# Loading the int32 weights as they are, casting them on the vector engine, and moving stores to other queues, in a fused attention and feed-forward layer

### What does this kernel compute?

```python
def attn(x, Wq, bq, Wk, bk, Wv, bv, Wo, bo):          # D=1024, H=16, seg=512, r=4
    Q = x @ Wq + bq; K = x @ Wk + bk; V = x @ Wv + bv
    Qs, Ks, Vs = split(Q), split(K), split(V)         # head h takes positions = h mod r
    scores = einsum('bnshd,bnshd->bnsh', Qs, Ks) * scaling
    probs = softmax(scores, axis=2)
    out = scatter_back(probs[..., None] * Vs)         # zeros elsewhere
    return out @ Wo + bo

def ffn(x, w_gate, w_up, w_down):                     # int32 [3072,1024] x2, [1024,3072]
    gate = x @ (w_gate / 127).T
    up = x @ (w_up / 127).T
    return (silu(gate) * up) @ (w_down / 127).T

x = x + layernorm(attn(layernorm(x), ...))            # x: [32, 2048, 1024] float32
x = x + layernorm(ffn(layernorm(x), ...))
```

### Which lines change?

The gate, up and down rows are now loaded by SyncE as int32, without a cast, into `tfi`, a tile of two slots that lies over the output staging `ostg`; VectorE casts them into the bf16 tiles that TensorE transposes. The stores of the transposed tiles go to the queue of ScalarE. The stores of the four attention parts go to ScalarE too: the first two are issued after the last gate tile, the other two after the last up tile, and GpSimd loads parts 2 and 3 once the first two stores have landed. The `w_down` rows come in thirds of 1024 columns. The first loads from `scr_q` wait for all four of its stores.

```diff
+        ostg_off = nc.sbuf_base
         ostg = E(nc.sbuf_tensor("ostg", [128, 3 * D], F32))
+        tfi = nc.alloc_sbuf_tensor_at("tfi32", [128, 2 * D], I32, offset=ostg_off)
...
             if rr >= 2:
-                P.wait("gpsimd", dstc)
+                P.wait("gpsimd", dstc, 32)
...
-            P.wait("sync", dwq[si])
-            P.op("sync", lambda sy, rr=rr, slot=slot: sy.dma_start(
-                out=scr_q[rr], in_=qkvo[:, slot:slot + 8192]), dstc, 16)
+            def _sq(rr=rr, slot=slot, si=si, dn=None):
+                P.wait("scalar", dwq[si], dn)
+                P.op("scalar", lambda s, rr=rr, slot=slot: s.dma_start(
+                    out=scr_q[rr], in_=qkvo[:, slot:slot + 8192]), dstc, 16)
+            _sq.__defaults__ = (rr, slot, si, dwq[si].n)
+            scrq_stores.append(_sq)
...
-                    P.wait("gpsimd", tc, M.get(("tfT", gi - 2), 0))
-                    P.op("gpsimd", lambda g, s=w_src, hc=hc, nat=nat, sl2=sl2: g.dma_start(
-                        out=nat, in_=s[128 * hc:128 * hc + 128, :]), dtf[sl2], 16)
-                    P.wait("tensor", dtf[sl2])
+                    P.wait("sync", vc, M.get(("tfc", gi - 2), 0))
+                    P.op("sync", lambda sy, s=w_src, hc=hc, sl2=sl2: sy.dma_start(
+                        out=tfi[:, D * sl2:D * sl2 + D],
+                        in_=s[128 * hc:128 * hc + 128, :]), dtf[sl2], 16)
+                    P.wait("vector", dtf[sl2])
+                    P.wait("vector", tc, M.get(("tfT", gi - 2), 0))
+                    P.op("vector", lambda v, nat=nat, sl2=sl2: v.tensor_copy(
+                        nat, tfi[:, D * sl2:D * sl2 + D]), vc)
+                    M[("tfc", gi)] = vc.n
+                    P.wait("tensor", vc, M[("tfc", gi)])
...
-                    P.wait("sync", vc, M[("tfE", gi)])
-                    P.op("sync", lambda sy, scr=w_scr, hc=hc, stg=stg: sy.dma_start(
+                    P.wait("scalar", vc, M[("tfE", gi)])
+                    P.op("scalar", lambda s, scr=w_scr, hc=hc, stg=stg: s.dma_start(
                         out=scr[hc], in_=stg), dst2[sl2], 16)
                     M[(w_key, hc)] = (dst2[sl2], dst2[sl2].n)
+                scrq_stores.pop(0)()
+                scrq_stores.pop(0)()
...
-                P.op("gpsimd", lambda g, dc=dc, nat=nat: g.dma_start(
-                    out=nat, in_=wd_d[128 * dc:128 * dc + 128, :]), dtf[sl2], 16)
-                P.wait("tensor", dtf[sl2])
                 for r in range(3):
+                    gi2 = 2 * HCN + 3 * dc + r
+                    sl3 = gi2 % 2
                     ps = p_tr[r % 2]
+                    P.wait("sync", vc, M.get(("tfc", gi2 - 2), 0))
+                    P.op("sync", lambda sy, dc=dc, r=r, sl3=sl3: sy.dma_start(
+                        out=tfi[:, D * sl3:D * sl3 + D],
+                        in_=wd_d[128 * dc:128 * dc + 128, D * r:D * r + D]),
+                        dtf[sl3], 16)
+                    P.wait("vector", dtf[sl3])
+                    P.wait("vector", tc, M.get(("wdT", dc - 2), 0))
+                    P.op("vector", lambda v, nat=nat, r=r, sl3=sl3: v.tensor_copy(
+                        nat[:, D * r:D * r + D], tfi[:, D * sl3:D * sl3 + D]), vc)
+                    M[("tfc", gi2)] = vc.n
+                    P.wait("tensor", vc, M[("tfc", gi2)])
...
-                P.wait("sync", vc)
-                P.op("sync", lambda sy, dc=dc, stg=stg: sy.dma_start(
+                P.wait("scalar", vc)
+                P.op("scalar", lambda s, dc=dc, stg=stg: s.dma_start(
                     out=scr_d[:, :, 128 * dc:128 * dc + 128].rearrange("h p d -> p h d"),
                     in_=stg.rearrange("p (h d) -> p h d", d=128)), dst2[sl2], 16)
...
                     else:
-                        P.wait("sync", dstc, M[("scrq", 3)])
+                        P.wait("sync", dstc, 64)
```

More of the change, by code:

```diff
@@ L323, in build_nc @@
             M[("tfE", -1)] = vc.n
+        scrq_stores = []
         for rr in range(4):
@@ L380, in build_nc @@
                 stg = h_sb[:, 2 * HID + sl2 * HID: 2 * HID + sl2 * HID + HID]
-                if dc < 2:
-                    P.wait("gpsimd", tc, M.get(("tfT", 2 * HCN - 2 + dc), 0))
-                P.wait("gpsimd", tc, M.get(("wdT", dc - 2), 0))
-                P.op("gpsimd", lambda g, dc=dc, nat=nat: g.dma_start(
-                    out=nat, in_=wd_d[128 * dc:128 * dc + 128, :]), dtf[sl2], 16)
-                P.wait("tensor", dtf[sl2])
                 for r in range(3):
+                    gi2 = 2 * HCN + 3 * dc + r
+                    sl3 = gi2 % 2
                     ps = p_tr[r % 2]
+                    P.wait("sync", vc, M.get(("tfc", gi2 - 2), 0))
[9 more added lines that the diff above has]
+                    P.wait("tensor", vc, M[("tfc", gi2)])
                     P.wait("tensor", vc)
@@ L430, in load_wqk @@
                         P.wait("sync", tc, M[("qkv_mm_done", u * 4 + rr - 2)])
+                        if u == 0:
+                            P.wait("sync", dstc, 64)
                     else:
-                        P.wait("sync", dstc, M[("scrq", 3)])
+                        P.wait("sync", dstc, 64)
                     P.op("sync", lambda sy, rr=rr, slot=slot: sy.dma_start(
```

### What did one profiled run look like?

The page is one execution under the profiler, slowest core; times in us unless marked ns, Lnnn a source line. Parts: engine busy times, 40 slices in busy tenths (PEclk is TensorE's granted clock), DMA queues, the critical chain, the costliest instruction groups (busy, mean ns, idle before and its releaser), DMA issues.

```text
span 3840.3 us, 35657 instructions; the slowest of 8 cores (3813.5 to 3840.3 us)
## 1 busy us (share of the span) xinstructions
PE 2682.0 (70%) x12651; PEld 1275.1 (33%) x12867; DVE 1092.2 (28%) x1924; ACT 804.9 (21%) x1473; POOL 119.2 (3%) x181
## 2 busy tenths in 40 slices
PE   0122579854997469954997469954997569955996
PEld 0122334322443234422443224422443234422442
DVE  1122331234113432234213432244113431244213
ACT  0000331124111331124111331124111331124111
POOL 2110000000000000000000000000000000000000
PEclk9999779976999679976998679976999679976998
DMA  7888212440225202450225202450226202450223
GB/s 146 168 157 159 93 34 88 126 165 28 72 80 189 99 28 77 123 183 28 68 81 192 99 28 77 124 183 28 71 80 190 99 29 76 129 178 28 72 85 129
DMA packets 197134, 392.49 MB, mean 102 GB/s; under 512 B 42808, under 2 KB 55120, under 8 KB 192352
## 3 DMA queue, kind: packets, MB, share of 16 engines
q1 hardware_dynamic: 156608, 295.76, 24.2%
q0 software_dynamic: 31136, 60.88, 8.3%
q10 hardware_dynamic: 9216, 33.56, 2.2%
HBM read 356.57 MB, written 60.82 MB: 109 GB/s over the span
## 4 chain that ended last, share of the span: by engine, by line
PE 60%; DVE 13%; DMA 12%; ACT 8%; issue 5%; POOL 0%; DVEq 0%; ACTq 0%; SPq 0%; another core or an unknown queue 0%; POOLq 0%
PE pg L757 17%; PE pu L763 17%; PE pd L823 16%; DMA ring_d<-scr_d 3%; PE pq L465 3%; DMA x_tm<-x 2%; ACT xh_tm L219 2%; DMA xhB<-wg 2%; ACT t_sb L719 2%; DVE x_tm L527 2%; PE pkv L465 2%; PE ptr L228 2%; DMA xhB<-wu 2%; DMA qkvo<-wo 1%; DVE y_sb L837 1%
## 5 line engine op out<-in xcount | busy, mean ns | idle before, releaser
L757 PE MATMUL pg<-xhB,ring_g 128*128 128x512 bf16 x3008 | 749.8, 391 | 10.9 <-DVE xhB L235 7.6
L823 PE MATMUL pd<-ring_d,h_sb 128*128 128x512 bf16 x3016 | 693.3, 388 | 91.1 <-DMA ring_d<-scr_d 50.9
L763 PE MATMUL pu<-xhB,ring_u 128*128 128x512 bf16 x3008 | 721.6, 380 | 3.5 <-issue 0.2
L779 DVE TENSOR_TENSOR h_sb<-silu_sb,pu 128x512 bf16<-128x512 bf16 x384 | 263.9, 687 | 1095.6 <-ACT silu_sb L774 1095.6
L774 ACT ACTIVATE silu_sb<-pg 128x512 bf16<-128x512 f32 x384 | 229.2, 597 | 1131.6 <-PE pu L763 1085.2
L823 PEld LDWEIGHTS pd<-ring_d,h_sb 128*128 128x128 bf16 x3072 | 301.0, 99 | 483.4 <-issue 148.2
L757 PEld LDWEIGHTS pg<-xhB,ring_g 128*128 128x128 bf16 x3072 | 307.7, 100 | 389.9 <-issue 48.2
L763 PEld LDWEIGHTS pu<-xhB,ring_u 128*128 128x128 bf16 x3072 | 301.6, 98 | 366.3 <-issue 7.0
L228 PE MATMUL ptr<-identb,xh_tm 128*128 128x128 bf16 x1024 | 98.9, 259 | 290.0 <-ACT xh_tm L219 275.7
L465 PE MATMUL pq<-xhB,qkvo 128*128 128x256 bf16 x512 | 109.7, 404 | 228.0 <-ACT v_sb L558 189.8
L465 PE MATMUL pkv<-xhB,qkvo 128*128 128x256 bf16 x1024 | 171.9, 340 | 122.1 <-ACT k_sb L515 117.7
(11 more groups left out here) (74 smaller groups left out, 1349.2 us busy)
## 6 DMA issues: line engine op xcount, KB each, us to landing
ring_d<-scr_d SPq DMA_DIRECT2D x384, 256.0 KB, 2.7
ring_g<-scr_g SPq DMA_DIRECT2D x192, 256.0 KB, 2.7
ring_u<-scr_u SPq DMA_DIRECT2D x192, 256.0 KB, 3.0
x_tm<-x POOLq DMA_DIRECT2D x64, 512.0 KB, 10.0
qkvo<-scr_q SPq DMA_DIRECT2D x32, 1024.0 KB, 6.4
qkvo<-scr_q SPq DMA_DIRECT2D x64, 512.0 KB, 6.9
out<-ostg ACTq DMA_DIRECT2D x64, 512.0 KB, 8.2
scr_q<-qkvo SPq DMA_DIRECT2D x4, 2048.0 KB, 9.0
```

The source lines that it names most:

```text
L757: P.op("tensor", lambda t, slot=slot, gsl=gsl, nt=nt, kcc=kcc, pg=pg: t.matmul(pg[:, 512 * gsl:512 * gsl + 512], ring_g[:, D * slot + 128 ...
L763: P.op("tensor", lambda t, slot=slot, gsl=gsl, nt=nt, kcc=kcc, pu=pu: t.matmul(pu[:, 512 * gsl:512 * gsl + 512], ring_u[:, D * slot + 128 ...
L779: P.op("vector", lambda v, gsl=gsl, ssl=ssl, hc=hc, nt=nt, pu=pu: v.tensor_mul(h_sb[:, D * hc + 512 * nt:D * hc + 512 * nt + 512], silu_sb ...
L823: P.op("tensor", lambda t, ji=ji, j=j, hf=hf, kcc=kcc, slot=slot, pd=pd: t.matmul(pd[ji][:, 512 * hf:512 * hf + 512], h_sb[:, D * kcc + 12 ...
```

### What were the times without the change?

| what | value |
|---|---|
| time of the kernel, 2 runs | 3840.3 us and 4071.89 us (median 3956.1 us) |
| profiled execution, its own time | 3841.82 us |
| profiled execution, span of the slowest core | 3840.3 us |
| spans of the 8 cores | 3813.5 to 3840.3 us |
| PE busy | 2682.0 us (70%) |
| DVE busy | 1092.2 us (28%) |
| ACT busy | 804.9 us (21%) |
| POOL busy | 119.2 us (3%) |
| chain that ended last | PE 60%, DVE 13%, DMA 12%, ACT 8%, issue 5% |
| DMA queue q0 (software), whole span | 60.88 MB, 8.3% of 16 engines |
| DMA queue q1 (hardware), whole span | 295.76 MB, 24.2% of 16 engines |

### What did the forecast say?

The prediction took transfers and the waits between them to bound the setup: 245 us of DMA work left, setup 277 us instead of 337, units unchanged, so 3840 becomes 3780 us, range 3735 to 3820 us.

### Faster or slower?

Change in run time: -1.0%.

The changed kernel is 1.04% faster: the ratio of its time to that of the kernel before is 0.9896, 95% interval 0.9878 to 0.9914. That is about 40 us of the 3830.69 us that is the median of the kernel before. The medians of all runs are 3793.76 us and 3830.69 us (11 and 10 runs). Both sets hold a few runs in which the chip was disturbed (up to 4123.64 and 4234.09 us), and the ratio leaves those out. The forecast was 3780 us, 60 us less: the direction and the range hold, and the gain is two thirds of what was said.

The account below looks back on a forecast made before the run.

Parts of the forecast that it names:

- That transfers bound the setup: Setup: transfers and the waits between them bound it, 295 us of DMA work in 337 us; TensorE at most 26 of 84.
- The load without a cast at 1.44 us: Setup weight loads: 512 KB uncast takes about 1.44 us instead of 2.13, so 50 us less DMA work, 245 us stay.
- The fill: Setup: 245 us of DMA work take 280 us at the fill of before, 0.88, or 258 us at 0.95; 277 taken.
- The chain of VectorE: Setup tile loop: in-order casts and evictions take 2.7 to 3.25 us a tile, 195 to 234 us for 72 tiles.
- The units: After the setup: the 8 units stay as they are.
- The way to the other side: Setup: uncast load costs as much as casting, cast takes 1.22 us, parts push the loop back; ends at about 3850 us.

### Why was the prediction right about the direction and too high about the gain?

**The main cause of the gain.** The kernel before brought in its attention weights with the tile loop standing: its first tile was evicted at 124.7 us. After the change parts and loop run together, and the first tile is evicted at 37.8 us, 87 us earlier. Sharing the DMA engines makes gate and up 34 us longer (195.2 us instead of 161.3) and down 10 us longer; what remains is the gain, and the first projection starts at 334.8 us instead of 375.9. The DMA work hardly fell: 296.5 us before and 286.9 us after, but it fills 0.960 of its stretch and not 0.872, since less of the time is spent in the loop alone; that loop fills no more than before (a share of 0.84 on core 0 against 0.87 before on core 2).

Most of this hangs on a queue of its own for the tile loads, beside that of the parts. With the new order alone, and the casting loads behind the attention parts on the one software queue, the first tile was evicted at 70.7 us and the first projection started at 366.4 us. With the whole change, but the int32 loads issued on the parts' queue and parts 2 and 3 behind the fifth up tile, the first tile came at 71.7 us, down took 20 us longer than in the changed kernel, the first projection started at 376.7 us and the kernel took 0.9993 of the time before: nothing was left of 41 us. So standing behind the first two parts costs 33 or 34 us, in both runs; the 20 us of down are a cost of the software queue that these runs don't explain.

The rest is the loop itself. With the new loads alone, and the parts first, gate and up took 142.1 us instead of 161.3, though the first projection started only 11.7 us earlier, as this run's loop also began 6.6 us later. The order alone gives 9.5 us, the new loads 11.7, and both 41.1: 20 us exist only when both are there, or some 13 without the later start. In the timed runs it is 0.18%, 0.47% and 1.04%, which leaves 15 us.

The Trainium skill, page "DMA: Bandwidth & Descriptors", section "Queues, rings and completion order", says that each DMA engine goes round the queues that have work, packet by packet. The traces agree: beside the parts, on its own queue, a gate load took 8.1 us in the median to land between 40 and 100 us, and behind them, on the same queue, the first took 27.7 us.

**That transfers bound the setup: right.** The prediction took the stretch as bound by DMA work and the gaps in it. Halving 46 of the 48 gate and up loads removed 30.8 us of DMA work and brought the first projection 19.3 us forward. A third slot for the int32 rows brought it 6.0 us forward and the fill to 0.985. Doubling every cast, some 54 us more on VectorE, cost 21.4 us. So a us of DMA work was worth 0.63 us and a us on VectorE 0.40 us: the bound is mainly DMA work, and the in-order chain of VectorE (cast, then eviction) lies close behind it.

**The load without a cast at 1.44 us: the term that was mis-sized.** The prediction priced a 512 KB load at the rate of a 256 KB store (0.72 us), and so expected 50 us less DMA work, 245 us in all. The load cost 1.72 us on the hardware queue, so 72 of them took 20 us more than forecast. The other side of the difference was too high as well. The casting load was read at 2.13 us on one core, from one stretch of gate and up tiles, and taken for down too. On the mean of the cores it cost 2.05 us in that stretch, but 1.59 us for a third of a down load, which brought 12 KB of a row at once: there was nothing to save on down, where a load now costs 1.7 us. Over all 72 the casting load cost 1.87 us. The real saving is 0.15 us a load on average and 9.6 us of work in all, not 50. For gate and up, going from the casting load to int32 on the same software queue took 2.05 to 1.91 us, and going on to SyncE's queue took it to 1.78 us with the loop alone, so cast and queue have about equal parts in it. These small steps come from different executions and windows, and one window of the kernel before differs from another by 0.07 us.

**The fill: too low, which made up for part of it.** The prediction assumed 245 us of work in 277 us, a fill of 0.88, as if the fill stayed that of before. It rose to 0.960. It rose because the parts now lie beside the loop, as the prediction had it, and not because the loop alone got fuller. The two errors run against each other: 287 us of work at 0.96 is 299 us, against a forecast of 277 and 340 us before (376 less 36). The gain is 41 us and not 60.

**The chain of VectorE: right at its lower end.** Two bounds were given for the cast, 0.69 us of a bf16 copy and 1.22 us of a float32 eviction. It took 0.69 us, and a tile 2.64 us where nothing was missing, against 2.7 us forecast. The prediction also said that this chain stays under the DMA work while parts load and above it otherwise. The doubled casts point that way: 36 us more of casts made gate and up 10 us longer beside the parts, and 18 us more made down, where no parts load, 12.5 us longer.

**The units: right.** From the first projection to the end the slowest cores took 3453.7 us before and 3448.3 us after. The mean of the cores fell by 12 us, but with the same units it was between 3430.9 and 3441.8 us in every kernel of the experiments, and 3440.3 us in the changed kernel: the execution of before was a long one.

**The way to the other side** was that the uncast load costs as much as the casting one, the cast takes 1.22 us, and the parts push the loop back by most of their 70 us. Its first condition nearly held, 1.72 us against 1.87 on average; the cast's 1.22 us did not come, and the loop by itself took 3.0 us a tile (142.1 us for 47), not 3.25. The rest of it came about: beside the parts gate and up took 195.2 us, 53 us more than with the new loads and the parts first, and the last stores of the parts did fall among those of down (85.2 us instead of 74.7). Still the kernel was faster, because its loop starts 87 us earlier.

**What stays open.** Whether a load costs more than a store because of the reads of eight cores from DRAM at once wasn't tried. Why down took 20 us longer when its int32 loads went on the software queue is open, and so is why a third of a down load cost less in the casting form. A third slot for the stores' staging, for which VectorE waited 78 us, wasn't tried. Nor was it tried what the move of the stores from SyncE to ScalarE is worth by itself; it is part of the 11.7 us of the new loads alone.

### What carries over to other kernels?

Look for a stretch of bulk transfers that a loop with small transfers of its own has to wait out, and at the queue on which each goes: here overlap gained 41 us when the short, urgent loads had a queue of their own, and at most 10 us when they stood behind large ones. The casting loads were all issued by GpSimd, on the software queue. The Trainium skill, "DMA: Bandwidth & Descriptors", section "SWDGE vs HWDGE vs iDMA", has a cast in a DMA for GpSimd only; no run here tries it elsewhere. So a cast on an idle engine can be worth its 0.69 us for the queue alone. Price a load by a load's row and a store by a store's, and each kind of load by its own row: gate and down differed by 0.46 us for the same bytes. Forecast work and fill apart: here the work stayed and the fill moved.

### What did the runs show of the hardware that was not expected?

- A 512 KB int32 load of gate or up rows (4 KB each) cost the DMA engines 2.05 us with a cast to bf16 and 1.91 us without, both on the software queue, and 1.78 us on the hardware queue of SyncE. The same bytes of down, cast in one load with 12 KB of each row, cost 1.59 us.
- Large loads hold back a small one on their own queue far more than on another: the first tile load behind eight of them landed after 27.7 us, and a tile load on SyncE's queue beside them after 8.1 us in the median.
- The int32 to bf16 cast of 128x1024 from SBUF took 0.69 us on VectorE, where the float32 to bf16 eviction of the same size from PSUM took 1.22 us. The Trainium skill, "VectorE: DVE Perf Modes", section "What auto-detection actually checks", gives a double rate to a single source and a destination that are both in SBUF; this case's two rows agree.
- Work taken away isn't time taken away even at a fill of 0.96: 30.8 us less DMA work gave 19.3 us.
